# GpSimd multiplies every fourth pair of exponential tiles, q and k rows arrive for four heads at a time, and the steps are reordered

## The edit

GpSimd gets the product of pairs 3, 7, 11 and 15, and VectorE keeps the other twelve. GpSimd also adds 1e-6 to the transposed adjacency in place, in four steps for a graph, once its column sums and the Laplacian product have read it; `probs` on VectorE becomes a plain product. The three parts of q and k are written to DRAM one by one, and their rows are read back for heads 0 to 3 and heads 4 to 7 apart, each group with semaphores of its own; TensorE waits for the first group before the first `max` and for the second before the ninth. The slots of nearly all steps are new.

```diff
--- before.py
+++ after.py
@@ -39,36 +39,41 @@
 MAXES = 16
 EXPS = 16
 RING = 6
+
+POOL_PAIRS = (3, 7, 11, 15)
+DVE_PAIRS = tuple(k for k in range(EXPS) if k not in POOL_PAIRS)
 SLOT = dict(
-    stats0=86, rstd0=89, shift0=94, relu0=92, turn0=0, hT0=1, seq=6, seqcopy=28, gcn=22, neg=31, x1=23,
-    degpow=58, degrs=47, stats1=24, rstd1=10, shift1=31, relu1=39, stats2=38, rstd2=19, scale2=38, turn2=44,
-    xnT=50, uv=45, vcopy=57, uscale=58, softin=57, soft=69, x2=63, x2b=73, stats3=72, rstd3=86, shift3=74,
-    relu3=74, turn3=73, hT3=75, qk=75, v=87, vcopy3=89, turnM0=39, splitM0=44, turnM1=63, splitM1=73,
-    outcopy0=88, outcopy1=99, outT=2, norm=2, turnY=10, yT=23, proj=14, x3=11, stats4=16, rstd4=0, shift4=18,
-    relu4=30, turn4=32, hT4=31, conv1=34, conv1relu=32, convsplit=27, emb=34, msg=39, parts=43, turnE=39,
-    copyE=44, nmpT=69, xconv=98, xrelu=88, grur=100, gater=110, gruz=97, gatez=105, gruh=103, gateh=122,
-    grun=105, nin=103, nact=123, new=107, back=120, x4=118,
+    stats0=81, rstd0=85, shift0=99, relu0=94, turn0=0, hT0=26, seq=16, seqcopy=28, gcn=20, neg=33, x1=22,
+    degpow=38, degrs=49, stats1=22, rstd1=7, shift1=25, relu1=47, stats2=33, rstd2=12, scale2=20, turn2=44,
+    xnT=49, uv=45, vcopy=54, uscale=55, softin=60, soft=59, x2=66, x2b=79, stats3=73, rstd3=80, shift3=78,
+    relu3=70, turn3=73, hT3=72, qk=74, v=88, vcopy3=92, turnM0=40, splitM0=42, turnM1=64, splitM1=78,
+    outcopy0=80, outcopy1=95, outT=1, norm=0, turnY=13, yT=26, proj=17, x3=6, stats4=10, rstd4=2, shift4=12,
+    relu4=30, turn4=35, hT4=35, conv1=37, conv1relu=44, convsplit=24, emb=26, msg=51, parts=34, turnE=40,
+    copyE=47, nmpT=63, xconv=98, xrelu=85, grur=100, gater=119, gruz=96, gatez=112, gruh=102, gateh=123,
+    grun=103, nin=101, nact=127, new=106, back=126, x4=112,
 )
 
 STEPS = dict(
-    max=(2, 3, 4, 7, 17, 28, 31, 35, 40, 44, 45, 46, 48, 51, 55, 60),
-    take=(1, 2, 3, 7, 18, 19, 25, 34, 45, 47, 48, 51, 53, 55, 57, 58),
-    scores=(47, 50, 54, 56, 59, 64, 69, 73, 74, 76, 82, 87, 88, 91, 99, 99),
-    exp=(59, 60, 60, 63, 64, 70, 70, 75, 76, 77, 84, 88, 88, 95, 99, 99),
-    probs=(53, 55, 61, 61, 75, 76, 79, 81, 83, 90, 99, 99, 99, 99, 99, 99),
-    use=(67, 67, 73, 73, 79, 81, 85, 85, 94, 96, 99, 99, 99, 99, 99, 99),
-    qpart=(76, 77, 78),
-    kpart=(76, 80, 87),
-    qrest=(77, 83),
-    krest=(82, 86),
-    agg=(16, 20, 21, 29),
-    lap=(49, 52, 54, 58),
-    colsum=(16, 28, 29, 30),
-    conv2=(35, 37, 37, 38, 38, 38, 39, 41, 44, 46, 65, 66, 71, 72, 73, 83, 89),
+    max=(0, 1, 3, 15, 18, 28, 36, 38, 41, 43, 45, 47, 50, 52, 56, 60),
+    take=(0, 0, 1, 2, 12, 18, 23, 28, 43, 45, 48, 50, 53, 57, 61, 64),
+    scores=(46, 49, 51, 52, 54, 58, 66, 72, 74, 75, 80, 82, 86, 90, 95, 96),
+    exp=(52, 56, 56, 58, 59, 62, 67, 71, 73, 75, 77, 78, 79, 85, 87, 89),
+    probs=(50, 56, 61, 82, 92, 95, 96, 98, 98, 99, 99, 99),
+    poolprobs=(75, 97, 97, 99),
+    eps=(99, 99, 99, 99),
+    use=(66, 68, 68, 69, 77, 78, 84, 85, 92, 94, 95, 95, 97, 98, 99, 99),
+    qpart=(73, 76, 78),
+    kpart=(74, 77, 79),
+    qrest=(75, 81),
+    krest=(80, 88),
+    agg=(24, 24, 26, 30),
+    lap=(50, 51, 52, 53),
+    colsum=(24, 29, 29, 30),
+    conv2=(39, 39, 39, 39, 40, 40, 40, 40, 41, 44, 48, 57, 57, 65, 71, 72, 81),
     dist=(42, 44),
-    near=(44, 50),
-    mask=(63, 63, 64, 65),
-    nmp=(61, 61, 61, 63),
+    near=(47, 51),
+    mask=(37, 59, 64, 68),
+    nmp=(49, 60, 61, 63),
 )
 
 
...
@@ -413,6 +420,24 @@
                                  weights[9 + 3 * k:12 + 3 * k].rearrange("a p n -> p a n")
                                  ).then_inc(s_tail_weights, 16)
 
+            def write_parts(front, part):
+                wait_alone(sp, s_qs, front.count(3, part + 1), s_passed_sp)
+                sp.dma_start(q_dram[front.par, part], q_part[:, part, :]).then_inc(s_qd[part], 16)
+                wait_alone(sp, s_ks, front.count(3, part + 1), s_passed_sp)
+                sp.dma_start(k_dram[front.par, part], k_part[:, part, :]).then_inc(s_kd[part], 16)
+
+            def load_rows(front, part, group):
+                first = 4 * group
+                for parts, stack, dram, written, stacked in (
+                        (Q_PARTS, q_st, q_dram, s_qd, s_qst), (K_PARTS, k_st, k_dram, s_kd, s_kst)):
+                    if group == 0:
+                        wait_alone(sp, written[part], front.count(16, 16), s_passed_sp)
+                    for s in range(SPLITS):
+                        if parts[s] == part:
+                            sp.dma_start(stack[HD * s:HD * s + HD, front.par, first:first + 4, :],
+                                         dram[front.par, part, HD * first:HD * (first + 4), :].rearrange(
+                                             "(h d) n -> d h n", d=HD)).then_inc(stacked[front.par][group], 16)
+
             def iteration(head, front, att, newest_tail, late):
                 if head:
 
@@ -423,7 +448,8 @@
                     load_front_weights()
                 if front:
 
-                    wait_alone(sp, s_pr, (front - 2).count(EXPS, EXPS), s_passed_sp)
+                    wait_alone(sp, s_pr, (front - 2).count(len(DVE_PAIRS), len(DVE_PAIRS)), s_passed_sp)
+                    wait_alone(sp, s_prp, (front - 2).count(len(POOL_PAIRS), len(POOL_PAIRS)), s_passed_sp)
                     sp.dma_start(adj_T[:, front.par, :, :],
                                  adj_t[front.index()].rearrange("(t p) n -> p t n", p=P)).then_inc(s_adj[front.par], 16)
                 if is_first(front):
@@ -444,22 +470,15 @@
                         sp.dma_start(out[late.index()].rearrange("(t p) d -> p t d", p=P),
                                      x3[:, late.par, :, :]).then_inc(s_out[late.par], 16)
                 if front:
-                    wait_alone(sp, s_qs, front.count(3, 3), s_passed_sp)
-                    sp.dma_start(q_dram[front.par].rearrange("a p n -> p a n"), q_part[:, :, :]).then_inc(s_qd, 16)
-                    wait_alone(sp, s_ks, front.count(3, 3), s_passed_sp)
-                    sp.dma_start(k_dram[front.par].rearrange("a p n -> p a n"), k_part[:, :, :]).then_inc(s_kd, 16)
-
+                    for part in range(2):
+                        write_parts(front, part)
                     wait_alone(sp, s_ep, (front - 2).count(2 * EXPS, 2 * EXPS), s_passed_sp)
-                    wait_alone(sp, s_qd, front.count(16, 16), s_passed_sp)
-                    for s, part in enumerate(Q_PARTS):
-                        sp.dma_start(q_st[HD * s:HD * s + HD, front.par, :, :],
-                                     q_dram[front.par, part].rearrange("(h d) n -> d h n", d=HD)
-                                     ).then_inc(s_qst[front.par], 16)
-                    wait_alone(sp, s_kd, front.count(16, 16), s_passed_sp)
-                    for s, part in enumerate(K_PARTS):
-                        sp.dma_start(k_st[HD * s:HD * s + HD, front.par, :, :],
-                                     k_dram[front.par, part].rearrange("(h d) n -> d h n", d=HD)
-                                     ).then_inc(s_kst[front.par], 16)
+                    load_rows(front, 0, 0)
+                    write_parts(front, 2)
+                    load_rows(front, 1, 0)
+                    load_rows(front, 2, 0)
+                    for part in range(3):
+                        load_rows(front, part, 1)
 
             pipeline(sp, iteration)
             for parity in range(2):
@@ -508,10 +527,21 @@
                 pool.wait_ge(s_var, value)
                 pool.tensor_tensor(out_[:, :], var[:, :], half_pow[:, 0:NT], ALU.pow).then_inc(s_rstd, 1)
 
+            def pool_probs(att, n):
+                k = POOL_PAIRS[n]
+                t, r = (k % 8) // 2, k % RING
+                pool.wait_ge(s_eps, att.count(NT, NT))
+                pool.wait_ge(s_e, att.count(2 * EXPS, 2 * k + 2))
+                pool.tensor_tensor(pr[:, r, :, :], adj_T[:, att.par, t, :].unsqueeze(1).to_broadcast([P, 2, N]),
+                                   pr[:, r, :, :], ALU.mult).then_inc(s_prp, 1)
+
             def iteration(head, front, att, newest_tail, late):
                 for slot in range(SLOTS):
                     if slot == SLOTS - 1 and is_first(head):
                         set_late_constants()
+                    if att:
+                        for n in due(slot, "poolprobs"):
+                            pool_probs(att, n)
                     if head and slot == SLOT["rstd0"]:
                         inverse_root(f_var, f_mom, f_rstd, s_fmom, s_fvar, s_frstd, head.count(4, 1),
                                      s_fh, head.count(3))
@@ -533,6 +563,11 @@
                                 last = pool.tensor_scalar(f_z[:, t, :], f_h[:, t, :], f_mom[:, t, 0:1],
                                                           f_rstd[:, t:t + 1], ALU.subtract, ALU.mult)
                             last.then_inc(s_fz, 1)
+                        for t in due(slot, "eps"):
```

(42 more changed lines are left out.)

## What the kernel has to compute

```python
q, k, v = split_heads(h @ Wq.T), split_heads(h @ Wk.T), split_heads(h @ Wv.T)
scores = einsum('bhqd,bhkd->bhqk', q, k) / sqrt(16)
scores = scores + log(adj + 1e-06)[:, None, :, :]
out = einsum('bhqk,bhkd->bhqd', softmax(scores, axis=-1), v)   # then @ Wo.T + bo
x = x + out
```

## Baseline

| quantity | before |
|---|---|
| time, median of 3 | 1373.19 us (1368.91 to 1373.54) |
| the profiled execution's own time | 1374.17 us |
| its span | 1372.4 us |
| TensorE busy | 1181.4 us (86%) |
| weight loads | 656.6 us (48%) |
| VectorE busy | 1012.6 us (74%) |
| ScalarE busy | 805.1 us (59%) |
| GpSimd busy | 301.8 us (22%) |
| chain that ended last | TensorE 47%, VectorE 35%, ScalarE 8%, issue 5%, DMA 2%, GpSimd 2%, queue of SyncE 1% |

### One profiled run, no edit

The page is one execution under the profiler, slowest core; times in us unless marked ns, Lnnn a source line. Parts: engine busy times, 40 slices in busy tenths (PEclk is TensorE's granted clock), DMA queues, the critical chain, the costliest instruction groups (busy, mean ns, idle before and its releaser), DMA issues.

```text
span 1372.4 us, 17822 instructions
## 1 busy us (share of the span) xinstructions
PE 1181.4 (86%) x5840; PEld 656.6 (48%) x5840; DVE 1012.6 (74%) x2441; ACT 805.1 (59%) x1553; POOL 301.8 (22%) x342
## 2 busy tenths in 40 slices
PE   2446899898989999898989999898989999898876
PEld 2223364555545464545545453645545453644343
DVE  1337587988979696988879696988879696976741
ACT  2225558484756657584856667584857667572522
POOL 4202031311404031311304031312303031300101
PEclk9667799999999999999999999999999999998989
DMA  4050604224060605123050606033060606041100
GB/s 119 1 107 1 139 1 73 75 43 97 10 138 9 139 9 95 52 52 88 22 127 9 139 9 121 26 57 83 31 117 9 138 9 131 9 64 37 39 8 8
DMA packets 82477, 83.76 MB, mean 61 GB/s; under 512 B 8144, under 2 KB 66000, under 8 KB 82384
## 3 DMA queue, kind: packets, MB, share of 16 engines
q1 hardware_dynamic: 82384, 82.61, 28.3%
HBM read 65.42 MB, written 16.78 MB: 60 GB/s over the span
## 4 chain that ended last, share of the span: by engine, by line
PE 47%; DVE 35%; ACT 8%; issue 5%; DMA 2%; POOL 2%; SPq 1%; POOLq 0%; DVEq 0%; ACTq 0%
DVE maxes L599 13%; PE p_out L1018 7%; PE p_exp L1005 6%; PE p_max L997 4%; PE p_conv L1188 3%; PE p_out L1188 3%; ACT pr L832 3%; PE p_f L1094 3%; PE p_out L1181 3%; DVE f_stat L582 2%; PE p_f L1086 2%; DVE pr L623 2%; PE p_conv L1156 2%; PE p_conv L1157 2%; PE p_conv L1158 2%
## 5 line engine op out<-in xcount | busy, mean ns | idle before, releaser
L599 DVE TENSOR_REDUCE maxes<-p_max 128x1 f32<-128x512 f32 x512 | 326.0, 680 | 127.1 <-PE p_max L997 126.4
L623 DVE SCALAR_TENSOR_TENSOR pr<-adj_T,pr 128x1024 f32<-128x1024 f32 x256 | 302.6, 1218 | 20.3 <-ACT pr L832 20.2
L832 ACT ACTIVATE pr<-p_exp 128x512 f32<-128x512 f32 x512 | 277.6, 596 | 60.7 <-PE p_exp L1005 57.5
L997 PE MATMUL p_max<-k_st,q_st 96*128 96x512 bf16 x512 | 175.0, 398 | 51.6 <-DVE maxes L599 30.6
L1005 PE MATMUL p_exp<-q_st,k_st 99*128 99x512 bf16 x512 | 167.8, 386 | 17.6 <-ACT pr L832 14.8
L1018 PE MATMUL p_out<-pr,vals 128*32 128x512 f32 x1024 | 137.6, 613 | 3.0 <-ACT o_T L848 3.0
L1156 PE MATMUL p_conv<-conv_h,w_conv2h 128*128 128x512 f32 x272 | 131.9, 485 | 3.4 <-DVE conv_l L740 3.4
L997 PEld LDWEIGHTS p_max<-k_st,q_st 96*128 96x128 bf16 x512 | 49.0, 99 | 139.3 <-DVE maxes L599 93.9
L506 POOL TENSOR_SCALAR t_var<-t_mom 128x4 f32<-128x4 f32 x16 | 3.7, 230 | 491.3 <-DVE t_mom L586 491.3
L1005 PEld LDWEIGHTS p_exp<-q_st,k_st 99*128 99x128 bf16 x512 | 45.9, 98 | 134.2 <-ACT pr L832 101.6
L1157 PE MATMUL p_conv<-conv_h,w_conv2l 128*128 128x512 f32 x272 | 108.4, 399 | 0.0
(11 more groups left out here) (178 smaller groups left out, 2000.2 us busy)
## 6 DMA issues: line engine op xcount, KB each, us to landing
adj_T<-adj_t SPq DMA_DIRECT2D x16, 1024.0 KB, 8.0
mask_T<-adj_t SPq DMA_DIRECT2D x16, 1024.0 KB, 10.5
q_st<-q_dram SPq DMA_DIRECT2D x96, 128.0 KB, 4.8
k_st<-k_dram SPq DMA_DIRECT2D x96, 128.0 KB, 8.0
q_dram<-q_part SPq DMA_DIRECT2D x16, 384.0 KB, 2.6
k_dram<-k_part SPq DMA_DIRECT2D x16, 384.0 KB, 3.1
x_in<-x SPq DMA_DIRECT2D x16, 256.0 KB, 9.2
out<-x SPq DMA_DIRECT2D x16, 256.0 KB, 2.4
```

The source lines that it names most:

```text
L599: dve.tensor_reduce(maxes[:, h, 2 * half + b:2 * half + b + 1], p_max[:, b, :], AX.X, ALU.max).then_inc(s_mx, 1)
L623: dve.scalar_tensor_tensor(out=pr[:, r, :, :], in0=adj_T[:, att.par, t, :].unsqueeze(1).to_broadcast([P, 2, N]), scalar=ADJ_EPS, in1=pr[:, ...
L832: act.activation(pr[:, k % RING, b, :], p_exp[:, b, :], ACT.Exp).then_inc(s_e, 1)
L997: pe.matmul(p_max[:, b, :], q_st[0:SCORE_ROWS, att.par, h, qb * P:qb * P + P], k_st[0:SCORE_ROWS, att.par, h, :], start=True, stop=True).t ...
```

## Forecast, written ahead of the run

TensorE and VectorE were taken to hold the end by turns in a period of about 75 us. 18 us from weightings plus 9 us from rows and order made about 27 us less: 1346 us, between 1308 and 1392 us.

## Measured

Change in run time: -2.3%.

The changed kernel took 1340.05 us (1337.85 to 1343.78), the kernel before 1373.32 us in the same comparison: a ratio of 0.9768, 95% interval 0.9738 to 0.9798, or 33 us less. The profiled execution has a span of 1335.7 us.

What follows compares the result with a forecast made beforehand.

Steps and rivals of the forecast that it cites:

- The sum of 27 us, and a time of 1346 us: Whole kernel: 18 us from the weightings plus 9 us from rows and order, predicted 1346 us; chance 0.60 for faster.
- A direct gain of 1.1 us a graph, 18 us over 16: VectorE's stretch of the chain, 625 to 672 us: one of its four weightings, pair 3, goes to GpSimd, saving 18 us.
- Rows and order: Earlier q and k rows and new order shift work into TensorE's 5.5 us standstill a period; about 9 of 88 us counted.
- GpSimd's price: On GpSimd: about 2.5 us a pair, 10 us a graph, estimated 5 us for epsilon; some 33 of 75 us, mostly hidden.
- The 1.3 us that the consumer of the last pair might wait: At GpSimd's last pair: its consumer may wait 1.3 us longer before attention's output can be copied out.
- The way to the other side: Reordered queues: TensorE waits 2 us more a period for GpSimd's products or a too-early step, about 1390 us; slower 0.27.

## Afterwards

### Why the prediction held in sum and failed in its terms

**The main cause.** Of the 33 us, 25 come from the new order and the rows in groups together, and about 6 from the four weightings on GpSimd. With all 16 weightings back on VectorE the kernel took 1346.35 us (0.9817 of before), with everything 1340.05 us (0.9768). The two intervals just overlap, so the 6 us are a size with a margin of some 5 us, and what they hang on is open: with the four weightings left out altogether the kernel took 1349.06 us, so it is not VectorE's lighter load as such. The order and the rows are worth little or worse than nothing singly: the rows alone gave 1362.59 us, 10 us less than before; the new slots alone 1451.1 us, 80 us more. The new slots put the first row maximum of a graph ahead of the front graph's turn and the late graph's gates, which until then covered the landing of q and k. Rows that all must land first leave TensorE idle for 6.3 to 6.6 us in the mean iteration, and its granted clock goes to the lower level for some 7 us each time; rows for four heads at a time let the first maximum start without a wait, 8.3 us after the last part of k is copied, instead of 15.5 us. The writing by parts and the reading by four heads were not tried apart.

How the two together bring 25 us is shown only in part. TensorE and VectorE had taken turns on 82% of the chain, and their share falls to 57%, but they do not work side by side for much longer: both are busy in 76% of the time before, in 78% with all weightings on VectorE and in 76% after, read over eleven periods of the traces. What the traces show is a shorter busy time of TensorE for the same matmuls, as told below.

**The sum of 27 us, and a time of 1346 us.** Right within 6 us, but by two errors that nearly cancel: 18 us were put down to the weightings and 9 us to rows and order, where the runs showed about 6 and 25. That the sum came out is luck.

**A direct gain of 1.1 us a graph, 18 us over 16, from the one weighting on VectorE's stretch that goes to GpSimd.** This term failed. It priced the weighting on the chain of the kernel before, and the chain didn't stay there. In the changed kernel no weighting of VectorE lies on the chain in the period read (600 to 676 us), and when the four weightings were left out altogether, the kernel took 1349.06 us, no faster. Besides, the load that left VectorE was mostly paid back: 64 weightings of 1.218 us make 78 us, but VectorE's weighting fell by only 20 us, from 302.6 to 282.5 us. One pair of instructions shows why (start, length, what), VectorE first, then GpSimd:

```profile
663.18 3.39 DVE L659 TENSOR_TENSOR pr<-adj_T,pr 128x1024 f32<-128x1024 f32 x1
```

```profile
662.99 2.50 POOL L535 TENSOR_TENSOR pr<-adj_T,pr 128x1024 f32<-128x1024 f32 x1
```

GpSimd starts 0.19 us earlier and ends at 665.49 us; VectorE's weighting, 1.22 us of work, ends at 666.57 us, 1.08 us after it. VectorE waited for GpSimd's whole product. Of the 192 weightings 33 started while one of GpSimd's pairs was being multiplied; they took 2.5 us on average and ended 1.08 us behind it each time. Another 15 met a mask product and took 2.03 us on average. The other 144 took 1.19 to 1.23 us, among them 28 that had started before GpSimd's product. The Trainium skill tells of this wait in "SBUF — State Buffer", section "SBUF: two separate sides": VectorE and GpSimd share a pair of ports under an exclusive lock, taken for the whole instruction, when a VectorE instruction with two SBUF inputs meets a GpSimd instruction that reads SBUF. By that rule the one that starts second waits for the whole of the other, and the 3.39 us here agree.

**Rows and order: at most the 5.5 us a period in which TensorE stands still, 88 us in all, of which a tenth was counted.** This term was too small, 9 us instead of 25. The tenth was a guess, and the bound looked at the wrong part of TensorE's time: with order and rows and all 16 weightings on VectorE the span fell by 29.8 us (1372.4 to 1342.6), TensorE's busy time by 24.5 us (1181.4 to 1156.9, with 5840 matmuls in both) and the time it stands still by only 5.3 us. Matmuls that follow each other without a pause overlap in the trace (two that start 0.23 us apart last 0.39 and 0.40 us), so fewer breaks shorten the busy time; the breaks fell from 19.8 to 15.6 a period. That they account for the 24.5 us was not tested. The term also treated rows and order as two gains to be added, where one needs the other.

**GpSimd's price: about 2.5 us for a pair, an estimated 5 us for four additions, some 33 of 75 us in all.** Right: 2.41 us for a pair, 4 x 1.53 = 6.1 us for the additions, 34.6 to 35.0 us busy in 75. The 1.3 us that the consumer of the last pair might wait hardly showed: TensorE's matmuls waited for GpSimd's pairs 1.6 us in the whole profile.

**The way to the other side: TensorE waits 2 us more in each period for a step put too early in line.** It didn't happen in the changed kernel, and it is the way both bad orders went: the first maximum ahead of its rows cost 80 us, and GpSimd's pair 3 ahead of the mask products, together with the old slots, by its trace 99 us.

**What holds the end now.** The chain of the changed kernel runs through SyncE's queue: 24 row loads take 12.5 us to issue instead of 5.7 us for 12, the next adjacency is issued behind them, about 3 us after the last weighting (before: 0.1 us), and lands 6.0 us later. This comes with order and rows, not with GpSimd: with all weightings on VectorE the queue and DMA already hold 22% of the chain, 16% after and 3% before. That this loop sets the period is read from the chain, and it agrees with the run in which leaving out four weightings brought nothing; a kernel that issues the adjacency ahead of the second group was not tried.

### What to carry to other kernels

In a pipeline of in-order queues a new order and earlier data are one change: price them together, by asking for each step moved forward whether what it reads has landed by then. Work taken from an engine is worth its share of the chain after the change, so look for what the chain will turn to next. And before a product moves from VectorE to GpSimd, see which of VectorE's two-input instructions will run beside it.

### What the hardware showed

- VectorE's product of two SBUF tiles and GpSimd's never ran side by side: VectorE's, where it came second, lasted up to 3.39 us instead of 1.22 us, GpSimd's up to 2.63 us instead of 2.35 us. It is no matter of VectorE's form of instruction: with the old fused form (scalar_tensor_tensor) on all 16 pairs, the 15 that met a mask product took 2.00 us on average. VectorE's row maxima, which read PSUM, kept their 0.68 us beside GpSimd.
- GpSimd added a constant to 512 columns in 1.53 us and multiplied two tiles of 512 columns in 1.28 us: the operation with one tile to read was the slower.
- With the new slots alone TensorE stood still from 647.8 to 654.0 us for the rows of q and k, and its granted clock was at 1.2 GHz, half of full speed, from 650.7 to 657.5 us; from 237 us on the clock fell like this once in every iteration, and the run's mean clock fell to 0.922.
- Half as large row loads landed much sooner, and the first row maximum waits for only 12 of the 24. The page's issues before (KB each, median us from issue to landing):

```profile
q_st<-q_dram SPq DMA_DIRECT2D x96, 128.0 KB, 4.8
k_st<-k_dram SPq DMA_DIRECT2D x96, 128.0 KB, 8.0
```

and after:

```profile
q_st<-q_dram SPq DMA_DIRECT2D x192, 64.0 KB, 2.5
k_st<-k_dram SPq DMA_DIRECT2D x192, 64.0 KB, 2.5
```
